# A GNN block on eight cores: the feed-forward residual added in PSUM by an identity product for the last batches, and another order of the tail

### What is the reference?

```python
h = relu(layernorm(x))
x = x + deg * (h @ Wi.T + b) + adj @ (h @ Wj.T)
h = relu(layernorm(x))
# attention block, four heads and then one output head
def gat_heads(x, W, a):
    Wh = einsum('bnf,hfo->bhno', x, W)
    e = leaky(f1 + f2)                     # f1, f2: Wh times the halves of a
    attn = softmax(where(adj > 0, e, -1e9))
    return attn @ Wh
h   = elu(gat_heads(h, W_heads, a_heads))  # heads side by side: 1024 features
out = elu(gat_heads(h, W_out, a_out))
ffn = relu(out @ w1 + b1) @ w2 + b2
y   = ffn + out                            # the feed-forward residual
x   = x + layernorm(y) * gamma + beta
```

### What was edited?

For units 2, 3 and 4 (`u >= SUMMED_FIRST`) the addition of `ob2` moves from VectorE to TensorE: `add_residual` multiplies the identity with `ob2` in float32 into the PSUM bank of `y`, and the feed-forward product is added onto it. `ffn_residual` is no longer called for these units; statistics and the product with gamma read the PSUM bank. Units 0 and 1 keep the old form. GpSimd's `out_plus_b2` for units 3 and 4 waits for the product of unit 2 instead of for its `y`.

```diff
+        SUMMED_FIRST = 2
@@ def out_plus_b2(u)
-                pool.wait_ge(y_ready, b)
+                if b - 1 < SUMMED_FIRST:
+                    pool.wait_ge(y_ready, b)
+                else:
+                    pool.wait_ge(y_psum, b)
@@ TensorE
+            def add_residual(u):
+
+                ts = unit(u)[1]
+                pe.wait_ge(constants, CONST_IDENT)
+                pe.wait_ge(ob2_ready, u + 1)
+                for i in ts:
+                    nc.tensor.matmul(tiles(BANK_Y[u])[:, i, :], ident[:, :], ob2[:, i, :], start=(i == ts[0]), stop=False)
@@ def ffn_output(u)
-                outs = [(tiles(BANK_Y[u])[:, i, :], i == ts[0],
+                outs = [(tiles(BANK_Y[u])[:, i, :], i == ts[0] and u < SUMMED_FIRST,
@@ def statistics_3(u)
-                dve.wait_ge(y_ready, u + 1)
-                statistics(y, st3, mv3, ve3, moments3, u, b, ts, t)
+                if u < SUMMED_FIRST:
+                    dve.wait_ge(y_ready, u + 1)
+                else:
+                    dve.wait_ge(y_psum, u + 1)
+                statistics(y if u < SUMMED_FIRST else tiles(BANK_Y[u]), st3, mv3, ve3, moments3, u, b, ts, t)
@@ def times_gamma(u)
+                full = y if u < SUMMED_FIRST else tiles(BANK_Y[u])
                 for i in ts:
-                    last = nc.vector.scalar_tensor_tensor(out=yg[:, i, :], in0=y[:, i, :], scalar=mv3[:, b, i, 0:1], in1=gamma_r[:, :],
+                    last = nc.vector.scalar_tensor_tensor(out=yg[:, i, :], in0=full[:, i, :], scalar=mv3[:, b, i, 0:1], in1=gamma_r[:, :],
```

The order of the tail, on TensorE and on VectorE:

```diff
@@ TensorE
             ffn_output(1)
+            pe.wait_ge(hh_ready[0], 4)
+            layer2(0, 3)
             head_out(4, 2)
             layer2(3, 3)
-            layer2(0, 3)
+            layer2(2, 3)
             layer2(1, 3)
-            layer2(2, 3)
-            pe.wait_ge(hh_ready[1], 4)
             turn_out(2)
-            pe.wait_ge(hh_ready[0], 4)
             rows_of(2, 3)
             pe.wait_ge(hh_ready[3], 4)
+            add_residual(2)
+            pe.wait_ge(hh_ready[2], 4)
             ffn_hidden(2)
-            pe.wait_ge(hh_ready[2], 4)
+            pe.wait_ge(y_ready, 2)
             turn_p(4, 3)
-            pe.wait_ge(y_ready, 2)
+            pe.wait_ge(ex_ready[4], 3)
             turn_p(4, 4)
-            pe.wait_ge(ex_ready[4], 3)
             head_out(4, 3)
             head_out(4, 4)
             ffn_output(2)
+            pe.wait_ge(f_full, 3)
             turn_out(3)
             pe.wait_ge(z_ready[2], 5)
             turn_out(4)
             ffn_hidden(3)
             ffn_hidden(4)
+            add_residual(3)
             ffn_output(3)
+            add_residual(4)
             ffn_output(4)
@@ VectorE
             times_gamma(1)
+            inverse(4, 3)
             hidden(2)
             output(1)
-            inverse(4, 3)
             hidden_low(2)
...
-            ffn_residual(2)
             statistics_3(2)
             times_gamma(2)
             output(2)
-            ffn_residual(3)
-            ffn_residual(4)
             statistics_3(3)
+            times_gamma(3)
             statistics_3(4)
-            times_gamma(3)
+            output(3)
             times_gamma(4)
-            output(3)
             output(4)
```

More of the change, by code:

```diff
@@ L127, in gnn_block_kernel @@
         BANK_H2T = [3, 6, 7, 2]
[L128 to L136, removed]
+        BANK_L2 = [0, 6, 4, 6]
+        BANK_OT = [0, 7, 3, 0, 2]
+        BANK_FF = [2, 0, 0, 3, 0]
+        BANK_Y = [6, 4, 1, 4, 5]
+        BANK_WH = [[4, 2, 5, 0], [2, 4, 0, 2], [6, 0, 4, 0]]
+        BANK_ROWS = [[0, 7, 7, 3], [7, 1, 2, 4], [7, 1, 0, 2]]
+        BANK_PT = [[1, 3, 3, 1, 0], [0, 4, 3, 6, 0], [7, 4, 4, 2, 0], [0, 2, 5, 3, 0], [2, 5, 3, 4, 5]]
+        BANK_PV = [[4, 3, 5, 7, 0], [6, 7, 2, 6, 0], [7, 4, 3, 0, 0], [6, 7, 4, 1, 0], [3, 7, 5, 6, 7]]
+        HEAD_ORDER = [[3, 1, 2, 0], [3, 1, 2, 0], [1, 2, 3, 0], [0, 3, 2, 1]]
         def tiles(k):
@@ L394, in _ @@
             rstd_1(1)
+            x_plus_bias(0)
             x_plus_bias(1)
@@ L409, in _ @@
             wo_low(0)
+            normalise(0, 0)
             wo_low(1)
@@ L413, in _ @@
             rstd_2(3)
-            normalise(2, 1)
             normalise(3, 1)
@@ L423, in _ @@
             out_plus_b2(0)
-            hidden_low(0)
             x1_plus_beta(3)
+            normalise(2, 3)
             rstd_3(0)
@@ L735, in _ @@
             head_out(0, 1)
-            pe.wait_ge(pt_hi[2], 2)
+            pe.wait_ge(hh_ready[1], 2)
             rows_of(2, 0)
-            pe.wait_ge(hh_ready[1], 2)
             head_out(2, 1)
@@ L1063, in _ @@
             h1t_high(0)
-            setup_bias()
             aht_high(0)
@@ L1109, in _ @@
             pt_high(1, 0)
-            normalise(0, 0)
             pt_high(2, 0)
@@ L1124, in _ @@
             probs(1, 1)
-            ht_high(2, 0)
             elu_exp(0, 0)
             probs(3, 1)
+            ht_high(2, 0)
             leaky(2, 1)
+            ht_high(0, 0)
             features_high(0, 1)
             probs(2, 1)
-            ht_high(0, 0)
             probs(0, 1)
@@ L1134, in _ @@
             normalise(0, 1)
+            normalise(2, 1)
             leaky(0, 2)
@@ L1139, in _ @@
             pt_high_kept(2, 1)
-            features2_high(0)
             pt_high(3, 1)
             features_high(0, 2)
+            affine_2(3, 1)
             probs(1, 2)
@@ L1147, in _ @@
             leaky(4, 0)
+            ht_high(0, 1)
             probs(0, 2)
             features_high(1, 2)
-            ht_high(1, 1)
             h2t_high(3)
@@ L1164, in _ @@
             features_high(0, 3)
-            normalise(3, 2)
+            normalise(2, 2)
             elu_exp(4, 0)
@@ L1176, in _ @@
             leaky(1, 3)
-            hidden_high(0)
             elu_exp(3, 2)
@@ L1180, in _ @@
             pt_high(4, 1)
+            ht_high(3, 2)
             probs(3, 3)
-            ht_high(3, 2)
+            ht_high(2, 2)
             features_high(2, 3)
-            ht_high(2, 2)
             probs(1, 3)
@@ L1189, in _ @@
             features_high(1, 3)
+            probs(0, 3)
             normalise(1, 3)
-            probs(0, 3)
             normalise(3, 3)
             pt_high(1, 3)
-            features2_high(2)
             pt_high(2, 3)
@@ L1200, in _ @@
             probs(4, 2)
-            hidden(1)
-            hidden_high(1)
             elu_exp(1, 3)
@@ L1206, in _ @@
             elu_exp(3, 3)
+            ht_high(0, 3)
             elu_exp(2, 3)
-            ht_high(0, 3)
+            ht_high(3, 3)
             elu_exp(4, 2)
-            ht_high(2, 3)
             features2_high(3)
@@ L1583, in _ @@
             setup_mask()
-            x_plus_bias(0)
+            setup_bias()
             shift_1(1)
@@ L1662, in _ @@
             inverse(3, 1)
+            affine_2(3, 0)
             masked(1, 2)
             pt_low(0, 1)
-            affine_2(3, 0)
             keep_f12_2(0)
@@ L1668, in _ @@
             elu_max(1, 1)
+            features2_high(0)
             masked(2, 0)
@@ L1671, in _ @@
             pt_low(3, 1)
-            affine_2(3, 1)
             features_low(0, 2)
+            ht_high(1, 1)
             elu_max(0, 1)
@@ L1677, in _ @@
             elu_max(3, 1)
+            inverse(1, 2)
             ht_high(3, 1)
-            inverse(1, 2)
-            ht_high(0, 1)
             normalise(1, 2)
@@ L1698, in _ @@
             elu_max(0, 2)
-            normalise(2, 2)
+            normalise(3, 2)
             features_low(0, 3)
@@ L1709, in _ @@
             maxima_last(1)
+            ht_high(1, 2)
             features2_low(1)
+            hidden(0)
             maxima(3)
-            hidden(0)
             elu_max(2, 2)
+            hidden_high(0)
+            hidden_low(0)
             inverse(4, 1)
-            ht_high(1, 2)
             elu_max(3, 2)
@@ L1730, in _ @@
             features_low(1, 3)
-            normalise(2, 3)
             features_low(2, 3)
@@ L1741, in _ @@
             pt_low(0, 3)
+            features2_high(2)
+            hidden(1)
             features2_low(2)
             elu_max(1, 3)
+            elu_max(0, 3)
             pt_low(2, 3)
-            elu_max(0, 3)
+            hidden_high(1)
             elu_max(3, 3)
-            ht_high(1, 3)
-            ht_high(3, 3)
             ht_low(0, 3)
-            ht_low(3, 3)
             elu_max(2, 3)
             ffn_residual(1)
-            ht_low(1, 3)
+            ht_high(2, 3)
+            ht_high(1, 3)
             inverse(4, 2)
+            ht_low(3, 3)
             statistics_3(1)
@@ L1758, in _ @@
             elu_last(2)
+            ht_low(1, 3)
             keep_f12_2(3)
```

### What does the profiler show before the change?

The page is one execution under the profiler, slowest core; times in us unless marked ns, Lnnn a source line. Parts: engine busy times, 40 slices in busy tenths (PEclk is TensorE's granted clock), DMA queues, the critical chain, the costliest instruction groups (busy, mean ns, idle before and its releaser), DMA issues.

```text
span 145.2 us, 3264 instructions; the slowest of 8 cores (144.5 to 145.2 us)
## 1 busy us (share of the span) xinstructions
PE 135.9 (94%) x996; PEld 126.7 (87%) x996; DVE 121.5 (84%) x406; ACT 115.0 (79%) x274; POOL 53.2 (37%) x54
## 2 busy tenths in 40 slices
PE   6999999999999999999999999999999999979920
PEld 2478869989999999999999999999999999959710
DVE  1348999899999999996998499979988489689982
ACT  4378997798999999989978996999989972185500
POOL 2104998309168501076106503045340240400630
PEclk9999999999999999999999999999999999999995
DMA  5889975000000000000000000000200000002022
GB/s 100 198 238 304 275 181 117 6 0 0 5 0 2 0 5 0 2 0 0 5 2 0 5 0 2 0 2 5 72 2 0 5 0 0 0 5 72 0 72 75
DMA packets 6707, 6.38 MB, mean 44 GB/s; under 512 B 801, under 2 KB 6562, under 8 KB 6690
## 3 DMA queue, kind: packets, MB, share of 16 engines
q1 hardware_dynamic: 6690, 6.17, 15.7%
HBM read 5.12 MB, written 1.05 MB: 43 GB/s over the span
## 4 chain that ended last, share of the span: by engine, by line
PE 71%; SPq 12%; DMA 5%; issue 3%; ACT 3%; DVE 2%; POOLq 1%; DVEq 0%; POOL 0%; ACTq 0%
PE bank L451 40%; PE bank L613 16%; PE bank L469 8%; DMA beta_r<-in_L_gnn_ln_beta_dram 5%; PE bank L460 4%; PE bank L572 3%; SPq L254 2%; SPq L262 2%; SPq L249 2%; SPq L230 1%; SPq L243 1%; ACT p_all L966 1%; DVE p_all L1298 1%; POOLq L34 1%; SPq L258 1%
## 5 line engine op out<-in xcount | busy, mean ns | idle before, releaser
L966 ACT ACTIVATE p_all<-z_all,negm 128x256 f32<-128x256 f32 x40 | 19.9, 502 | 0.4 <-DVE negm L1429 0.4
L955 ACT ACTIVATE z_all<-z_all,f 128x256 f32<-128x256 f32 x40 | 17.9, 503 | 0.7 <-DVE m L1419 0.5
L1419 DVE CUSTOM_DVE_ANT_0 z_all<-bank,mask 128x256 f32<-128x256 f32 x40 | 14.5, 421 | 3.3 <-PE bank L572 1.9
L451 PE MATMUL bank<-pt_hi,wh_hi 128*128 128x256 f32 x64 | 13.6, 293 | 0.0
L1473 DVE SCALAR_TENSOR_TENSOR hh_all<-p_all,bank 128x512 f32<-128x512 f32 x16 | 10.8, 683 | 3.3 <-ACT p_all L1000 3.2
L613 PE MATMUL bank<-wo_hi,ht_hi 128*128 128x258 f32 x64 | 13.3, 289 | 0.0
L1257 DVE TENSOR_TENSOR pt_lo<-bank,pt_hi 128x512 fp32r<-128x512 f32 x17 | 11.6, 686 | 2.0 <-ACT pt_hi L982 1.9
L613 PE MATMUL bank<-wo_lo,ht_hi 128*128 128x258 f32 x64 | 12.9, 283 | 0.0
L451 PE MATMUL bank<-pt_hi,wh_lo 128*128 128x256 f32 x64 | 12.7, 279 | 0.0
L333 POOL TENSOR_TENSOR rs<-ve,neg_half 128x2 f32<-128x2 f32 x8 | 5.7, 714 | 17.6 <-DVE ve L1314 17.6
L451 PE MATMUL bank<-wv_hi,h2t_hi 128*128 128x344 f32 x48 | 11.8, 327 | 0.0
(11 more groups left out here) (169 smaller groups left out, 416.4 us busy)
## 6 DMA issues: line engine op xcount, KB each, us to landing
z_all<-in_L_gnn_W_heads_dram SPq DMA_DIRECT2D x4, 256.0 KB, 7.4
hh_all<-in_L_gnn_W_out_dram SPq DMA_DIRECT2D x1, 1024.0 KB, 9.4
x_all<-in_x_dram SPq DMA_DIRECT2D x3, 256.0 KB, 6.6
out_dram<-x_all SPq DMA_DIRECT2D x3, 256.0 KB, 2.6
wij<-in_L_gnn_W_t_dram SPq DMA_DIRECT2D x2, 256.0 KB, 4.7
w_f<-in_L_gnn_w_dram SPq DMA_DIRECT2D x2, 256.0 KB, 7.9
x_all<-in_x_dram SPq DMA_DIRECT2D x2, 128.0 KB, 2.4
p_all<-in_adj_t_dram SPq DMA_DIRECT2D x1, 256.0 KB, 4.4
```

What stands on the lines that cost most here:

```text
L451: last = nc.tensor.matmul(dst, lhs, rhs, start=(fresh and step == 0 and m == 0), stop=(ends and closing and step == 1 and m == len(passes) ...
L955: nc.scalar.activation(z[h][:, i, :], z[h][:, i, :], ACT.Prelu, bias=f1, alpha=SLOPE).then_inc(leaky_ready[h], 1)
L966: last = nc.scalar.activation(p[h][:, i, :], z[h][:, i, :], ACT.Exp, bias=m, accum_out=rsum[h][:, b, i, :])
L1419: last = nc.vector.tensor_tensor_reduce(z[h][:, i, :], tiles(BANK_ROWS[k][b])[:, h % 2, :], mask[:, i, :], 1.0, -3e38, ALU.add, ALU.max, m ...
```

### What were the times without the change?

| | before |
|---|---|
| time, median of 3 runs | 147.25 us (147.15 to 147.4) |
| the profiled execution's own time | 146.98 us |
| its span, first to last instruction | 145.2 us |
| TensorE (PE) busy | 135.9 us, 94% |
| VectorE (DVE) busy | 121.5 us, 84% |
| ScalarE (ACT) busy | 115.0 us, 79% |
| GpSimd (POOL) busy | 53.2 us, 37% |
| share of PE in the chain that ended last | 71% |

### What was expected?

TensorE was taken as the limit up to its last product, then VectorE's queue. Saving 1.4 us and paying 1.0 gave net -0.4 us, less 0.05 for unit 2: 146.85 us predicted, range 146.2 to 147.6.

### Did it help?

New time over old: 0.9951, so close to no change.

The changed kernel takes 0.9951 of the time of the kernel before, 95% interval 0.9935 to 0.9966. On 147.24 us that is -0.72 us (0.0049 x 147.24), with -0.50 to -0.96 us inside the interval: about 146.5 us.

A forecast was written before the change was run, and what follows sets the result against it.

The forecast's parts named there:

- what the identity products cost TensorE: Tail, units 3 and 4: two products at 0.50 us in an unbroken run move TensorE's end by +1.0 us, to 139.86.
- VectorE after the last product: Tail: unit 3's statistics and gamma product run under TensorE's last products, leaving about 2.25 us instead of 3.64; saves 1.4 us.
- Unit 2: Ahead of unit 2's hidden layer: two identity products, 1.0 us, largely fill TensorE's 0.71 us idling; cost 0 to 0.1 us.
- The middle of the kernel: From 110 to 120 us TensorE is busy without a gap, so moves between the other engines count as zero.
- The other side: Unit 2's gap hides under half of its 1.0 us; with units 3 and 4's 1.0 us: 147.7 us; slower 0.18.

### Why was the prediction right, and where a term was mis-sized?

**The main cause.** The kernel is faster because the two half batches that end it (units 3 and 4, the halves of the last batch; unit 2 is the batch before) have their residual added by TensorE, as an identity product in PSUM, instead of by VectorE. After the last product VectorE's queue of small operations sets the end. It ended 3.64 us after the last product before the change and 2.30 us after it in the changed kernel, while TensorE's last product came 0.56 us later. The sum of both shows in a stretch between two fixed points, from the start of the transposition of unit 2's output on TensorE to the end of the last output on VectorE: 16.09 us before and 15.31 us after, -0.78 us on every core. Of these, 0.16 us are due to the new order of VectorE's last operations, in which units 3 and 4 alternate, and the other 0.62 us to the sum: with the old order and all else of the change the stretch was 15.47 us. With the residual of only these two units in PSUM, and the rest of the change kept, it was 15.30 us. With only this and the alternating order put into the old kernel it was 15.37 us. With all of the change but these two it was 16.03 us, and the time 1.0001 of the old kernel's (0.998 to 1.0021).

**Direction and size.** Forecast was 146.85 us, a gain of 0.4 us, with a range of 146.2 to 147.6. Measured was a ratio of 0.9951, about 146.5 us, a gain of 0.72 us (0.50 to 0.96 by the interval), so more than was forecast. The forecast's own arithmetic is loose by less than 0.1 us: a saving of 1.4 us less 1.0 and 0.05 us of cost is a gain of 0.35 us, which is 146.9 us.

**The step that was mis-sized: what the identity products cost TensorE.** The forecast took 0.50 us for a product, from eight records (four products) that last 2.00 us, called TensorE's last run of products unbroken, and added two identity products to it in full: +1.0 us. The real delay of the last product was 0.56 us. Three things make up the difference. A product is 0.43 us: in the changed kernel's chain of waits the identity product stands with 0.43 us and two feed-forward products with 0.86 us. And the run was not unbroken: TensorE had idled about 0.25 us there in two short waits for ScalarE, which makes the hidden values of units 3 and 4 (done at 136.72 and 137.62 us, weight loads at 136.83 and 137.72 us); the identity products, which do not need them, took the place of these waits. Without any identity product, but with the rest of the change, the last product comes 0.06 us earlier. In numbers: 0.87 for two products, less 0.25 of the old idle time, less 0.06, is 0.56 us. A merged row of a timeline is from the first start to the last end; with a wait and the end of the last product inside, 2.00 us were 1.72 us of products, and a division by the count gives too much.

**VectorE after the last product: right in mechanism, with a wait left out.** Forecast were 2.25 us against 3.64 before, by having unit 3's statistics and gamma product run while TensorE works on unit 4. Measured were 2.30 us, and the statistics of unit 3 began 1.26 us before TensorE's end. The forecast's terms add up to 2.17 us, not 2.25: 0.1 to the start, 0.75 from the statistics of unit 4 to the next large operation, and three operations at 0.44. Measured on one core were 0.03, 0.79 and 1.47 us. The last term is larger because the last output starts 0.99 us after the one before it, where two steps of 0.40 would be 0.80: it needs the gamma product just ahead of it and unit 4's inverse deviation from GpSimd, which is ready only 0.10 us before. That this came out near 2.25 is in part luck, an addition rounded up against a wait that nobody had counted.

**Unit 2: right, and for the right reason.** Forecast was that its two products lie in TensorE's wait for ScalarE, at a cost of 0 to 0.1 us. The hidden layer behind them starts 1.62 to 1.63 us after the transposition of unit 2's output both before and after, and with them or without them the last product ends at the same time (12.39 us). What was not said is that summing unit 2 in PSUM gains nothing either: with units 3 and 4 done so, taking unit 2 back to VectorE left the stretch at 15.30 us. Unit 2 alone in PSUM gave 0.07 us, with VectorE waiting 0.69 us for unit 3's product.

**The middle of the kernel: right.** The forecast counted all moves between VectorE, ScalarE and GpSimd as zero, since TensorE has no gap there; in the old kernel it was busy for 99.6 of the 100 us from 20 to 120 us. The kernel with all of them, and the residuals back on VectorE in the old order, took 1.0001 of the old time, with 0.2% to either side.

**The order of the last VectorE operations.** The forecast did not separate it from the sum in PSUM. It is worth 0.16 us with the sum in PSUM (15.47 us with the old order) and costs 0.14 us without it (16.23 us in the old kernel with only the order changed). So it pays only together with the sum. By the timelines, without the residual in VectorE's queue unit 3's gamma product is through before unit 4's statistics can start, and with it the alternating order delays unit 4's residual to 1.07 us after its product. In both cases the last output waits for GpSimd's inverse deviation or the gamma product, which costs 0.19 us of what the order could give.

**The other side did not come.** The strongest case against a gain was that unit 2's products would be hidden by less than half and that TensorE's added work would outweigh the saving, for 147.7 us. TensorE did get all the added work, 137.0 against 135.9 us busy, yet the two products of unit 2 lay wholly in a wait for ScalarE, and of the other two 0.25 us lay in waits for it.

**Reading PSUM instead of SBUF.** The statistics took 0.43 us from PSUM and 0.42 us from SBUF, the gamma product 0.48 us from either. The Trainium skill, VectorE: DVE Perf Modes, cycle table in the section on the TRN2 errata, gives VectorE a fixed term of 120 cycles with a source in PSUM and of 58 with one in SBUF; at its 0.96 GHz that would be 0.065 us more, an estimate from that page. Here the difference is 0.01 us or less, and the measurement decides. The same skill, PSUM — Partial Sum Buffer, section on the four PSUM rules, says that a starting value other than 0 should go through TensorE as an identity product that opens the group, or be added when the bank is read out; the old kernel does the second and the changed one the first, and the runs price the two for 128x256 values: 0.43 us of TensorE against 0.42 us of VectorE.

**What stays open.** The shorter stretch (0.78 us) and the shorter rest of the span behind it (2.42 us before and 2.21 us after, means of the eight cores in one execution each) would together give about 1.0 us, where 0.72 us (0.50 to 0.96) was measured. In the changed kernel TensorE began the transposition of unit 2's output between 126.02 and 127.67 us on the eight cores, in the old one between 125.91 and 126.74 us, in one execution each; whether the larger spread is real, and where it comes from, is not known. Over many executions the cores of the kernel with all of the change but the sum and the order were 0.04 us shorter than the old kernel's, so no loss ahead of the tail is shown. And with the two units' sum and the alternating order put alone into the old kernel, cores ended 0.92 us earlier in the mean and the slowest core 0.65 us earlier, but the time ratio was 0.9989 (0.9957 to 1.002), with 0.39 us more outside the cores' spans than the old kernel had; why is not known.

### What carries over to other kernels?

Where two engines share a tail, an operation of equal price on both (0.43 against 0.42 us here) is worth moving to the engine that still has waits ahead of the last result, away from the one whose queue sets the end; what matters is which of the two has idle time there, not which is busier over the kernel. An addition that follows a product can open the product's own PSUM group, so that it runs before the product's operands are ready. Of a bundle of moves measure the stretch between two fixed points on every core: it agreed to 0.02 us where the whole time needed ten executions to see 0.7 us.

### What did the runs show of the hardware that was not expected?

- The last VectorE output waits for a tiny GpSimd operation, the power of 128x1 values that gives the inverse deviation. In four of the five kernels with the alternating order it ends 0.09 us before that output starts, and VectorE stands still for 0.11 us; in the changed kernel it ends 0.10 us before. Two large VectorE operations start 0.40 us apart also when they are of different kinds, if nothing is waited for.
- The same GpSimd operation took 0.55 us beside VectorE operations that read PSUM or that take statistics, and 0.74 to 0.77 us beside a VectorE product or output whose two large operands both lie in SBUF. This is so in every kernel here, but no run changed this alone.
- The mean granted clock of a core in these profiles says little about its work: it was 0.987 to 0.995 before and 0.991 to 1.000 after. The windows of the kernel before, around and behind the last product (columns: PE, PEld, DVE, ACT, POOL busy, granted clock, DMA share, GB/s), show the clock falling only once TensorE is through (138.86 us), when nothing waits for it any more:

```profile
126.00:139.00 13.00, 11.77 (x75) 9.50 (x73) 10.81 (x35) 7.39 (x19) 3.55 (x4) 1.00 0.06 21
139.00:142.50 3.50, 0.00 (x0) 0.00 (x0) 3.36 (x11) 0.00 (x0) 1.29 (x2) 0.85 0.23 77
142.50:145.20 2.70, 0.00 (x0) 0.00 (x0) 0.00 (x0) 0.00 (x0) 0.00 (x0) 0.50 0.29 97
```

  The last stretch is at 1.2 GHz, half of the 2.4 GHz before. On every core of both kernels the granted clock up to the last product was 1.00, so the difference of the means comes from the time behind it: 5.9 to 6.3 us before and 4.4 to 4.6 us after, in which the clock falls.
- An execution's own time was 1.8 us longer than its longest core span in nearly all kernels, and 2.2 us in one that differs from the old kernel by a few instructions at the end.
